# Half-group moves of the turned keys, with the squares that stay copied by ScalarE

## The edit

A group of four tiles moves in two halves, one for each two of the four squares of query partitions. The flipped tiles get a ring of their own, `turns`, of two groups, and the moved keys a ring of three halves. Of the sixteen squares of a group the four that stay on their partitions are copied by ScalarE (`stay`), two after the exponential of the steps 4k+6 and two after that of 4k+8, and twelve transfers are left. The value products of a half work on 256 columns and come in the steps 4k+9 and 4k+11. SyncE no longer waits for the moves of the group before. In kind 1 the sets of queries are of two tiles, one step ahead; layer 0 gets a ring of three sets in place of two. The steps of the fill in kind 1 move, and some buffers change places (`vt` of later pairs goes to a free half of `x`).

```diff
...
-PARTS = (4, 4, 2)
+PARTS = (4, 2, 2)
...
-VALUE = (8, 7, 4)
+VALUE = (8, 9, 4)
...
-RING = 3
...
-MOVES = SQUARES * SQUARES
...
-SET_RING = 2
+HALVES_OF = 2 * GROUPS_OF
+MOVES = SQUARES * SQUARES // 2 - SQUARES // 2
+TURN_RING = 2
+KEY_RING = 3
+SET_RING = (3, 2, 2)
+VALUE_AFTER = (9, 11)
+STAY_AFTER = (6, 8)
...
-VALUE_STEP = (2, GROUP, 2)
+VALUE_STEP = (2, GROUP // 2, 2)
...
-EARLY = ({96: ((0, 0),), 102: ((0, 1),)}, {96: ((0, 0),), 98: ((0, 1),), 99: ((1, 0),), 100: ((1, 1),)})
+EARLY = ({96: ((0, 0),), 102: ((0, 1),)}, {96: ((0, 0),), 98: ((0, 1),), 100: ((1, 0),), 102: ((1, 1),)})
...
-    Fill(16, ((0, 0, 1, 1, 2, 2), (3, 3, 4, 4, 5, 5)), ((8, 8, 9, 9, 10, 10), (11, 11, 12, 12, 13, 13)), (6, 7)),
+    Fill(16, ((0, 0, 1, 1, 2, 2), (3, 3, 4, 4, 5, 5)), ((10, 10, 11, 11, 12, 12), (13, 13, 13, 14, 14, 14)), (8, 9)),
...
-        if self.kind == 2:
+        if self.kind:
             k = (s + 1) // 2 if s % 2 else 0
         else:
-            k = (s + 3) // 4 if s % 4 == 1 else 0
-        return k if SET_RING <= k < self.sets else None
+            k = (s + 6) // 4 if s % 4 == 2 else 0
+        return k if SET_RING[self.kind] <= k < self.sets else None
+
+    def halves_at(self, s):
+
+        found = []
+        for half in range(2):
+            group, rest = divmod(s - VALUE_AFTER[half], GROUP)
+            if rest == 0 and 0 <= group < GROUPS_OF:
+                found.append(2 * group + half)
+        return found
...
-        def flip_slot(group):
-            return 2 * group % RING
-
-        def key_slot(group):
-            return (2 * group + 1) % RING
-
...
-            spread = ring[:, flip_slot(g // GROUP), :] \
+            spread = turns[:, g // GROUP % TURN_RING, :] \
...
-        def move_from(group, a, b):
-            return ring[a * SQUARE:(a + 1) * SQUARE, flip_slot(group), b * TOK:(b + 1) * TOK]
-
-        def move_to(group, a, b):
-            return ring[b * SQUARE:(b + 1) * SQUARE, key_slot(group), a * TOK:(a + 1) * TOK]
-
-        def key_tile(group, kt):
-            return ring[:, key_slot(group), :].rearrange("p (a k c) -> p a k c", a=SQUARES, k=QT)[:, :, kt, :]
-
-        def moved_all(u, group):
-            return f"moved{group % 2}", u.at(f"moved{group % 2}", 16 * MOVES * (group // 2 + 1))
+        def move_from(half, a, b):
+            a += half % 2 * SQUARES // 2
+            return turns[a * SQUARE:(a + 1) * SQUARE, half // 2 % TURN_RING, b * TOK:(b + 1) * TOK]
+
+        def move_to(half, a, b):
+            return ring[b * SQUARE:(b + 1) * SQUARE, half % KEY_RING, a * TOK:(a + 1) * TOK]
+
+        def key_tile(half, kt):
+            keys = ring[:, half % KEY_RING, :].rearrange("p (a k c) -> p a k c", a=SQUARES // 2, k=QT)
+            return keys[:, :, kt, :]
+
+        def moved_all(u, half):
+            name = f"moved{half % KEY_RING}"
+            return name, u.at(name, 16 * MOVES * (half // KEY_RING + 1))
+
+        def set_of(kind, k, part):
+            if kind == 0 and k % SET_RING[0]:
+                return sets[:, k % SET_RING[0] - 1, part, :]
+            both = (sa, sl)[part]
+            if kind == 0:
+                return both[:]
+            wide = PARTS[kind] * P
+            return both[:, k % SET_RING[kind] * wide:(k % SET_RING[kind] + 1) * wide]
+
+        def value_turn(kind, n):
+            return x[:, n - 2, 1, :] if kind == 1 and n >= 2 else vt[:]
+
+        def value_split(n):
+            return (vop0, vop1)[n % 2]
...
-            def move(u, group):
-                sp.wait_ge(S["flipped"], u.at("flipped", GROUP * (group + 1)))
-                if group:
-                    name, count = moved_all(u, group - 1)
-                    sp.wait_ge(S[name], count)
+            def move(u, half):
+                if half % 2 == 0:
+                    sp.wait_ge(S["flipped"], u.at("flipped", GROUP * (half // 2 + 1)))
+                if half == KEY_RING - 1:
+                    sp.wait_ge(S["v_ps"], u.at("v_ps", 4))
+                if half >= KEY_RING:
+                    sp.wait_ge(S["value_ps"], u.at("value_ps", half - KEY_RING + 1))
                 for b in range(SQUARES):
-                    for a in range(SQUARES):
-                        sp.dma_start(move_to(group, a, b), move_from(group, a, b)).then_inc(S[f"moved{group % 2}"], 16)
+                    for a in range(SQUARES // 2):
+                        if b != half % 2 * SQUARES // 2 + a:
+                            sp.dma_start(move_to(half, a, b), move_from(half, a, b)) \
+                                .then_inc(S[f"moved{half % KEY_RING}"], 16)
...
                     if s % GROUP == 1 and s > GROUP:
-                        move(u, s // GROUP - 1)
+                        for half in range(2):
+                            move(u, 2 * (s // GROUP - 1) + half)
...
-                def group_values(group):
+                def half_values(half):
+                    group = half // 2
                     head = group * GROUP // QT
-                    name, count = moved_all(u, group)
+                    name, count = moved_all(u, half)
                     pe.wait_ge(S[name], count)
-                    pe.wait_ge(S["o_dve"], u.at("o_dve", group))
-                    if group * GROUP % QT == 0 and head % 2 == 0:
-                        pe.wait_ge(S["v_done"], u.at("v_done", head + 2))
+                    pe.wait_ge(S["stayed"], u.at("stayed", (half + 1) * SQUARES // 2))
+                    cols = slice(half % 2 * HALF // 2, (half % 2 + 1) * HALF // 2)
+                    if half % 2 == 0:
+                        pe.wait_ge(S["o_dve"], u.at("o_dve", group))
+                        if group * GROUP % QT == 0 and head % 2 == 0:
+                            pe.wait_ge(S["v_done"], u.at("v_done", head + 2))
                     for kt in range(QT):
-                        half = kt % 2
-                        mm = pe.matmul(pvb[half * D:(half + 1) * D, 0, :], vals[:, head // 2 % 2, kt, head % 2, :],
-                                       key_tile(group, kt), start=(kt < 2), stop=(kt >= QT - 2))
+                        side = kt % 2
+                        mm = pe.matmul(pvb[side * D:(side + 1) * D, 0, cols], vals[:, head // 2 % 2, kt, head % 2, :],
+                                       key_tile(half, kt), start=(kt < 2), stop=(kt >= QT - 2))
                     mm.then_inc(S["value_ps"], 1)
...
                     if kind == 1:
-                        if u.out_of(s) is not None:
-                            group_values(u.out_of(s))
+                        for half in u.halves_at(s):
+                            half_values(half)
                     elif 0 <= g < u.tiles and g % 2 == 0:
...
                 def set_high(k):
-                    if k >= SET_RING:
-                        act.wait_ge(S["score_ps"], u.at("score_ps", (k - SET_RING + 1) * PARTS[kind]))
+                    if k >= SET_RING[kind]:
+                        act.wait_ge(S["score_ps"], u.at("score_ps", (k - SET_RING[kind] + 1) * PARTS[kind]))
                     wide = PARTS[kind] * P
                     part = k * PARTS[kind] % HT[kind] * P
-                    act.activation(sa[:, k % SET_RING, 0:wide],
+                    act.activation(set_of(kind, k, 0),
                                    heads[:, head_at(kind, k * PARTS[kind] // HT[kind]), part:part + wide],
...
-                for k in range(SET_RING if kind else 0):
+                def stay(half):
+                    if half % 2 == 0:
+                        act.wait_ge(S["flipped"], u.at("flipped", GROUP * (half // 2 + 1)))
+                    if half == KEY_RING - 1:
+                        act.wait_ge(S["v_ps"], u.at("v_ps", 4))
+                    if half >= KEY_RING:
+                        act.wait_ge(S["value_ps"], u.at("value_ps", half - KEY_RING + 1))
+                    for a in range(SQUARES // 2):
+                        b = half % 2 * SQUARES // 2 + a
+                        act.activation(move_to(half, a, b), move_from(half, a, b), ACT.Copy).then_inc(S["stayed"], 1)
+
+                for k in range(SET_RING[kind] if kind else 0):
                     set_high(k)
...
                         exponential(s)
+                    if kind == 1:
+                        for half in range(2):
+                            if s >= STAY_AFTER[half] and (s - STAY_AFTER[half]) % GROUP == 0 \
+                                    and (s - STAY_AFTER[half]) // GROUP < GROUPS_OF:
+                                stay(2 * ((s - STAY_AFTER[half]) // GROUP) + half)
...
                     group = g // GROUP
-                    if g % GROUP == 0 and group >= 2:
-                        dve.wait_ge(S["value_ps"], u.at("value_ps", group - 1))
+                    if g % GROUP == 0 and group >= TURN_RING:
+                        for half in range(2):
+                            name, count = moved_all(u, 2 * (group - TURN_RING) + half)
+                            dve.wait_ge(S[name], count)
```

(44 more changed lines are left out.)

## The program it belongs to

```python
qkv = x.reshape(B, S, C) @ qkv_w.T + qkv_b             # S = 1024, C = 768
attn = jnp.einsum('bqc,bkc->bqk', q * scale, k)
attn = attn + rel_h[:, :, :, :, None] + rel_w[:, :, :, None, :]   # layer 1 only
attn = jax.nn.softmax(attn, axis=-1)
out = jnp.einsum('bqk,bkc->bqc', attn, v)
out = out @ proj_w.T + proj_b
x = x + out
```

## Baseline

| what | value |
| --- | --- |
| time, median of 3 runs | 1669.24 us |
| profiled execution: its own time / span of the slowest core | 1665.84 us / 1663.9 us |
| spans of the 8 cores | 1653.7 to 1663.9 us |
| TensorE / VectorE / ScalarE / GpSimd busy, whole span | 85 / 60 / 45 / 34% |
| first and last flip, layer 1 | 445.1 and 814.5 us |
| first and last flip, layer 2 | 967.1 and 1333.4 us (96 flips) |
| busy from 970 to 1360 us: TensorE, VectorE, ScalarE, GpSimd | 299.35, 270.37, 174.13, 149.69 us |
| the same from 440 to 820 us | 315.43, 270.30, 171.69, 149.73 us |
| granted TensorE clock in the two stretches, 440 to 820 and 970 to 1360 us | 0.93 and 0.91 of full speed |
| idle of TensorE before value products, waiting for transfers, 440 to 820 us | 45.3 us in 12 waits |
| the same, 880 to 1360 us | 60.7 us in 14 waits |

### Its profile

How to read it: one execution, slowest core, us unless ns; L and a number is a source line. 1 busy time by engine, 2 the same in 40 slices (tenths; PEclk the granted TensorE clock), 3 DMA queues, 4 the chain that set the end, 5 groups by cost and what they waited for, 6 DMA issues and landing times.

```text
span 1663.9 us, 19046 instructions; the slowest of 8 cores (1653.7 to 1663.9 us)
## 1 busy us (share of the span) xinstructions
PE 1418.2 (85%) x6684; PEld 1026.4 (62%) x6684; DVE 1002.1 (60%) x1567; ACT 747.4 (45%) x1339; POOL 559.0 (34%) x506
## 2 busy tenths in 40 slices
PE   5999888999879888896789978788876689799997
PEld 4778877775646555553467855445543357688876
DVE  6237785534556676777545367767767836644553
ACT  2247774237534444454223455444544502345552
POOL 0236662120433444343111244443443311323220
PEclk9999999999989999998899999989988879889999
DMA  4510002320256466656632145666676551300002
GB/s 118 133 29 1 2 1 74 148 61 29 54 139 149 112 143 153 147 131 150 149 122 104 48 112 119 148 158 137 139 164 140 128 137 64 98 27 24 25 10 58
DMA packets 58062, 161.53 MB, mean 97 GB/s; under 512 B 15344, under 2 KB 16368, under 8 KB 57840
## 3 DMA queue, kind: packets, MB, share of 16 engines
q1 hardware_dynamic: 54816, 152.71, 37.4%
q10 hardware_dynamic: 3152, 7.61, 1.2%
HBM read 52.51 MB, written 7.08 MB: 36 GB/s over the span
## 4 chain that ended last, share of the span: by engine, by line
PE 52%; DVE 16%; SPq 13%; ACT 6%; DMA 5%; issue 5%; POOL 3%; ACTq 0%; DVEq 0%; POOLq 0%
SPq L443 13%; PE pvb L811 8%; DVE negmax L1354 7%; PE scb L529 4%; ACT probs L1082 4%; PE scb L530 3%; PE scb L531 3%; DMA ring<-ring 3%; PE scb L820 3%; PE scb L824 3%; PE scb L822 3%; PE pjb L529 3%; PE pvb L796 2%; PE pjb L531 2%; PE pjb L530 2%
## 5 line engine op out<-in xcount | busy, mean ns | idle before, releaser
L1515 POOL TENSOR_SCALAR probs<-probs,rinv 128x1024 f32<-128x1024 f32 (+2 forms) x312 | 295.6, 949 | 567.6 <-DVE rinv L1359 567.5
L1082 ACT ACTIVATE probs<-scb,negmax 128x1024 f32<-128x1024 f32 (+2 forms) x248 | 222.7, 898 | 210.1 <-DVE negmax L1354 209.2
L811 PE MATMUL pvb<-ring,vals 128*64 128x512 f32 x768 | 216.0, 714 | 106.0 <-DMA ring<-ring 106.0
L1472 POOL TENSOR_TENSOR wlow<-wraw,whigh 128x768 fp32r<-128x768 f32 x82 | 151.4, 1847 | 434.1 <-ACT whigh L912 434.1
L1354 DVE TENSOR_REDUCE negmax<-scb 128x1 f32<-128x1024 f32 (+2 forms) x248 | 234.8, 947 | 102.8 <-PE scb L748 84.5
L1385 DVE STREAM_TRANSPOSE ring<-probs 128x1024 f32<-128x1024 f32 x192 | 237.3, 1236 | 0.8
L811 PEld LDWEIGHTS pvb<-ring,vals 128*64 128x64 f32 x768 | 60.2, 162 | 238.1 <-issue 120.1
L529 PE MATMUL pjb<-xh,whigh 128*128 128x512 f32 x348 | 145.3, 417 | 28.1 <-ACT vals L958 13.0
L1378 DVE TENSOR_TENSOR x<-pvb,x 64x512 f32<-64x512 f32 (+1 forms) x77 | 50.2, 652 | 185.4 <-ACT x L1042 185.0
L530 PE MATMUL pjb<-xl,whigh 128*128 128x512 f32 x348 | 137.8, 396 | 0.0
L531 PE MATMUL pjb<-xh,wlow 128*128 128x512 f32 x348 | 137.5, 395 | 0.0
(11 more groups left out here) (178 smaller groups left out, 2893.1 us busy)
## 6 DMA issues: line engine op xcount, KB each, us to landing
ring<-ring SPq DMA_DIRECT2D x768, 128.0 KB, 2.3
wraw<-wq_in SPq DMA_DIRECT2D x24, 384.0 KB, 4.4
wraw<-wo_in SPq DMA_DIRECT2D x24, 384.0 KB, 3.4
wraw<-wk_in SPq DMA_DIRECT2D x20, 384.0 KB, 3.1
wraw<-wv_in SPq DMA_DIRECT2D x20, 384.0 KB, 3.2
x_mid<-x ACTq DMA_DIRECT2D x12, 512.0 KB, 5.3
probs<-x_mid SPq DMA_DIRECT2D x12, 512.0 KB, 4.1
x<-xT_in SPq DMA_DIRECT2D x6, 512.0 KB, 10.5
```

Of the source, the lines that this page charges most:

```text
L811: mm = pe.matmul(pvb[half * D:(half + 1) * D, 0, :], vals[:, head // 2 % 2, kt, head % 2, :], key_tile(group, kt), start=(kt < 2), stop=(k ...
L1082: act.activation(prob_of(kind, g, t), score_of(kind, g, t), ACT.Exp, bias=negmax[:, g % COLS:g % COLS + 1], accum_out=rsum[:, g % COLS:g % ...
L1472: pool.tensor_tensor(wlow[:, slot], wraw[:, slot], whigh[:, slot].bitcast(F32), ALU.subtract) \
L1515: pool.tensor_scalar(prob, prob, rinv[:, g % COLS:g % COLS + 1], 1.0, ALU.mult, ALU.mult) \
```

## A guess before measuring

Transfers were taken to bound the dense layers before, and a two-step loop through copies and sets after. Gains of 52 us and 8 us at the ends, less about 5 us, made 55 us: 1614 us, range 1580 to 1650 us.

## On the chip

Slower: a run takes 1.6% more time than it did.

| | before | after |
| --- | --- | --- |
| time, median of 4 runs | 1669.07 us (1668.53 to 1670.39) | 1695.65 us (1693.55 to 1695.94) |
| ratio, 95% interval | 1 | 1.0155 (1.0138 to 1.0173) |
| profiled execution: its own time / span of the slowest core | 1665.84 / 1663.9 us | 1693.55 / 1691.7 us |
| layer 1, first to last flip | 378.3 us | 399.3 us |
| layer 2, first to last flip | 366.3 us | 389.8 us |

A forecast was written before the change was run, and what follows sets the result against it.

The forecast's parts named there:

- the transfers set the pace before: Dense layers before the change: sixteen transfers, 0.63 us apart, the last landing 2.3 us later, hold up the value products.
- 12.5 us from the last flip of a group to its products: Dense layers before: sixteen issues and the last landing take 12.5 us of a 15.4 us group.
- a copy at 1.07 us: ScalarE: each of four copies per group costs about 1.07 us, estimated from its copies of 512 and 768 columns.
- the half-width products at about 5 us more: Value products of 256 columns cost a little over half of those of 512, taking about 5 us off the gain.
- about 8 us back at the ends of the layers: End of each dense layer: about 4 us of transfers and products saved, 8 us in all.
- the loop over two steps: Dense layers: exponential, copies, set high, set low, scores, maximum, exponential, with hand-overs 7.3 us, or 14.7 us a group.
- the forecast gain of 52 us: Two dense layers: 23.75 groups times savings of 0.8 and 1.4 us, 52 us.
- the loop without the third score product: Second dense layer: the same loop without that product takes about 14.0 us a group.
- its pace of layer 1: First dense layer: a loop of 14.7 us a group was to save 0.8 us in each of 23.75 groups.
- a way to slower: Copies and late sets take 8 us for two steps, 16 us a group, 1685 us; slower by over 0.2%: 0.09.

## Looking back

### Why the prediction was wrong

The forecast was 1614 us, and the kernel took 1695.65 us, slower than the 1669.07 us before. The main cause is the copies that ScalarE makes of the squares that stay on their partitions. With these squares left to transfers, and the rest of the change kept, the kernel took 1582.4 us: the rest of the change is worth 87 us, and the copies cost 113 us. ScalarE has idle time left (it is busy for 235.64 of 350 us in layer 1), so it is the copies' place that counts: two of 1.05 us stand right behind every second exponential. The next exponential, and the query set that the scores after it need, stand behind them in ScalarE's program order.

- The forecast said that the transfers set the pace before, and that halves would take their wait away. That was right: no product waits for a transfer after the change, against 106 us before. The forecast's 12.5 us from the last flip of a group to its products is too much, as the chain of waits has 11.8 us (1136.87 to 1148.66 us). Twelve transfers in place of sixteen were not needed: sixteen in halves wait as little. No run tells the halves apart from what came with them, the rings of their own and the wait that SyncE dropped.
- It put a copy at 1.07 us. That was right: 1052 ns. A copy covers 32 partitions, and takes as long per column as those of 128 from which the size was estimated. The Trainium skill's page "ScalarE: Activation LUTs" (What ACT_TABLE_LOAD costs) gives 186 ns plus 0.833 ns per column for an ACTIVATE with immediate scale and bias on a tile of 128 partitions, which makes an estimate of 1039 ns here. The trace agrees within 2%.
- It put the half-width products at about 5 us more. Eight of them take 1.88 us, so a group takes 3.76 us instead of 3.58 us, 9 us in 48 groups. The size was nearly twice that, and it matters little.
- It expected about 8 us back at the ends of the layers. The time outside the flips fell by 16.7 us, 11.1 us of it behind the last flips of the two layers and 5.6 us before the first flip of layer 1, which it had not counted.
- The step that failed is the size of the loop over two steps: exponential, copies, high and low part of the set, scores, maximum, exponential. It was put at 7.3 us in layer 1 and 7.0 us in layer 2, and two steps took 8.41 and 8.21 us. With 7.96 and 7.71 us before, the forecast gain of 52 us became a loss of 44.5 us. Three things were missing, read from a stretch of layer 2. First, ScalarE does other work between the copies and what follows: the read of new values and a weight split, 0.69 and 0.73 us. Second, in two steps of every four another loop closes, with the read of the value products (0.60 us) and their addition (0.69 us) ahead of the maximum: 7.49 us. Third, the scores took 1.99 us instead of about 1.0 us. TensorE had been idle for 3.54 us before them, waiting for their set, and ran them at 0.43 us per matmul instead of 0.23 us, at a granted clock of 0.55, mostly its level of 1.2 GHz. The Trainium skill's page "TensorE: Matmul & The Clock Gate" (Part 1) gives 426.7 ns from start to start for 512 columns at 1.2 GHz. The 0.43 us agree. Such slow scores are not the rule: over the layer the first matmul of a score product is recorded at 472 ns on average, against 424 ns without copies, while those of this stretch at the lower clock are recorded at 630 ns.
- Two of its sums were off as well. By its own terms the loop without the third score product is 13.7 us a group, not 14.0 us. And its pace of layer 1 fits 369.4 us, from 445.1 us on, where the first flip was at 436.2 us. From the true 378.3 us, 15.93 us a group, its own loop would have gained 1.2 us a group instead of 0.8 us. With both put right the forecast gain, and the miss, would have been larger.
- It named a way to slower: copies and late sets that take 8 us for two steps, and 1685 us in all. That is what happened. A slower kernel was given 9%.

How much of the 113 us lies in which loop, these runs show. With a third set buffer and the sets made three steps ahead, the copies untouched, the kernel took 1643.46 us, 52 us less. With the maximum taken ahead of the reciprocal and the addition as well, it took 1625.68 us, 18 us less, nearly all of it in layer 2. The 43 us from there to the kernel without copies are not taken apart by a run. The trace shows TensorE waiting there for values and sums that ScalarE reads out behind the copies, and a lower granted clock (0.93 against 0.98 from 980 to 1270 us).

The place of the copies shows in the starts of the exponentials too. In layer 2 of the changed kernel an exponential behind copies starts 4.42 or 3.63 us after the one before, against 2.86 and 2.66 us with the copies left out, while the other steps take 4.60 and 4.24 us against 4.31 and 4.24 us. With one copy per half instead of two, the other square going by a transfer, the kernel took 1609.31 us: 96 copies of 1.05 us were worth 86 us. Moved behind the odd exponentials, all the copies made it 1719.66 us, since they then stand before the read of the value products, for whose addition VectorE holds the next maximum.

The small late sets (two tiles, one step ahead) by themselves, put into the kernel before, made no difference (ratio 0.9994). They brought 75 us of waits of the scores there, but these took the place of waits for transfers, which fell from 106 to 37 us. Late sets may thus still cost something in the kernel at 1582.4 us, where the scores wait 69.9 us for them; no run has neither late sets nor copies.

### What to carry to other kernels

An engine with idle time is not free to take work: in an in-order engine that sits in a loop over steps, what counts is whether the added instruction stands between a result and the next one that waits for it. Sum that loop with everything the program order puts into it, reads and additions of other stages included, and do it for each parity of the steps; then compare it with the pace of the steps. And when a change has two parts against the same wait, time each alone: here the moves in halves were enough without the copies (1582.4 us), and the copies gave more than all of it back (1695.65 us). A part that shows no difference alone can have hidden behind the old bound, as the late sets did; look at its waits, and not only at the time.

### What the runs showed of the hardware

A copy of 32 partitions by 1024 columns on ScalarE takes 1052 ns, close to the 1115 ns of an exponential of 128 partitions by 1024 columns in the kernel before. So it is the columns that are paid for: four squares copied one by one take 4.2 us, although together they fill only 128 partitions. SyncE's transfers of 128 KB within the on-chip memory took 0.59 us per issue and 2.3 us to landing with twelve per group, and 0.59 us and 2.4 us with sixteen in halves, so their number mattered only while a product waited for the last of them. The granted clock from 980 to 1270 us was 0.94 of full speed before the change, 0.90 in the changed kernel, 0.91 with the sets ahead, and 0.98 with one copy per half and with none. No run here varies the clock by itself.
